# Destination rows gathered in the dense stage of a two-layer graph network, half of the centring on ScalarE

### What is the reference?

```python
h = maximum(layernorm(x), 0)                       # every node
# layer 0: messages from src rows of h, summed by dst; angle from the sums
x = x + cos(angle) * selfconn(h) + sin(angle) * lin2(segment_sum(message(h[src], edge_attr, edge_attr_8), dst))
h = maximum(layernorm(x), 0)
# layer 1: messages from src rows of h, summed by dst
m = segment_sum(message1(h[src], edge_attr), dst)
x = x + relu(linear(m))
```

### Which lines change?

- The rows of `xa` at the destinations are gathered in the first stage, into two buffers `x_d`, and stored to a table `own_tab` in DRAM; the second stage loads them from there by SyncE, one plain DMA a set, into `x_q`.
- In the first stage GpSimd's step is dealt out: half of the dense sum, one source gather (two sets ahead, before one), one own-row gather, twice a step.
- The dense centring of row groups 4 to 7 (the 128 columns from 32 on) is done by four ScalarE activations as mean minus x; the copy after the transpose takes it back by `scale=-1.0` in its Relu. VectorE keeps groups 0 to 3 and the first 32 columns of all.
- In the third stage gathers and scatters are issued in pairs of tiles, gathers 6 tiles ahead in place of 7.

```diff
     row_tab = scratch("row_tab", (T, P), i32)
+    own_tab = scratch("own_tab", (Q, P, GQ * XW))
     carry_tab = scratch("carry_tab", (T, P))
...
         i_src = two("i_src", [P, GQ], i32)
-        i_dst = four("i_dst", [P, GQ], i32)
+        i_dst = two("i_dst", [P, GQ], i32)
         i_put = four("i_put", [P, GQ], i32)
...
         x_e = two("x_e", [P, GQ * XW])
+        x_d = two("x_d", [P, GQ * XW])
         h_e = sb("h_e", [P, GQ * P])
...
         d_sq1 = sem("dense_root1_ready")
-        d_cen = sem("dense_centred")
+        d_cen = sem("dense_first_half_centred")
+        d_cna = sem("dense_second_half_centred")
         d_tr = sem("dense_h_transposed")
...
-        r_ix = sem("p2_index_copied")
+        o_ix = sem("own_index_copied")
+        o_g = sem2("own_rows_gathered")
+        o_st = sem2("own_rows_stored")
         r_px = sem("p2_put_copied")
         r_cv = [sem(f"p2_sums_loaded{i}") for i in range(4)]
-        r_g = [sem(f"p2_node_rows{i}") for i in range(4)]
+        r_g = [sem(f"p2_own_rows_loaded{i}") for i in range(4)]
         r_ln1 = sem("p2_moments1")
...
+            def own_store(q):
+                j = q.mod(2)
+                sp.wait_ge(o_g[j], q.over(2, 64, 64))
+                sp.dma_start(own_tab[q.times(1)], x_d[j][:, :]).then_inc(o_st[j], 16)
+
             def step(v, last=False, laststore=False):
...
                     p1_store(q - 2)
+                    own_store(q - 2)
...
                 sp.wait_ge(e_st[j], 16 * ((Q + 1 - j) // 2))
-
+                sp.wait_ge(o_st[j], 16 * ((Q + 1 - j) // 2))
+            sp.wait_ge(d_x1, 4 * U)
+
+            def p2_own(q):
+                k = q.mod(4)
+                wait(sp, r_x1, q.times(2, -6))
+                sp.dma_start(x_q[k], own_tab[q.times(1)]).then_inc(r_g[k], 16)
...
             def p2_sums(q):
...
             def p2_step(v):
+                if v.within(Q):
+                    p2_own(v)
                 if (v - 1).within(Q):
...
-            def gather(rows, into, width, index, signal):
+            def gather(rows, into, width, index, signal, tiles):
                 pool.sem_inc(s_turn, 1)
-                for t in range(GQ):
+                for t in tiles:
                     nc.gpsimd.indirect_dma_start(
...
-            def scatter_tile(rows, tile, index, t, signal):
+            def scatter(rows, tiles_of, index, signal, tiles):
                 pool.sem_inc(s_turn, 1)
-                nc.gpsimd.indirect_dma_start(
-                    rows, bass.IndirectOffsetOnAxis(ap=index[:, t:t + 1], axis=0), tile, None,
-                    bounds_check=N - 1, oob_is_err=False).then_inc(signal, 16)
+                for t in tiles:
+                    nc.gpsimd.indirect_dma_start(
+                        rows, bass.IndirectOffsetOnAxis(ap=index[:, t:t + 1], axis=0), tiles_of[:, t * D:(t + 1) * D], None,
+                        bounds_check=N - 1, oob_is_err=False).then_inc(signal, 16)
...
-            def p1_gather(q):
-                j = q.mod(2)
-                pool.wait_ge(e_ix, q.times(1, 1))
-                wait(pool, e_cen, q.times(1, -1))
-                wait(pool, e_scl, q.times(3, -3))
-                gather(xa, x_e[j], XW, i_src[j], e_g[j])
-
-            def dense_y(u):
+            def p1_gather(q, tiles):
+                j = q.mod(2)
+                if 0 in tiles:
+                    pool.wait_ge(e_ix, q.times(1, 1))
+                    wait(pool, e_cen, q.times(1, -1))
+                    wait(pool, e_scl, q.times(3, -3))
+                gather(xa, x_e[j], XW, i_src[j], e_g[j], tiles)
+
+            def own_gather(q, tiles):
+                j = q.mod(2)
+                if 0 in tiles:
+                    pool.wait_ge(o_ix, q.times(1, 1))
+                    wait(pool, o_st[j], q.over(2, 16))
+                gather(xa, x_d[j], XW, i_dst[j], o_g[j], tiles)
+
+            def dense_y(u, h):
                 j = u.mod(2)
-                for h in range(2):
-                    pool.wait_ge(d_h1, u.times(2, h + 1))
-                    if h == 0:
-                        wait(pool, d_sto[j], u.over(2, 16))
-                    for k in (2 * h, 2 * h + 1):
-                        a, b = 2 * k * D, 2 * (k + 1) * D
-                        ins = nc.gpsimd.tensor_tensor(yo[j][:, a:b], x1[j][:, a:b], h1[j][:, a:b], ALU.add)
-                    ins.then_inc(d_y, 1)
+                pool.wait_ge(d_h1, u.times(2, h + 1))
+                if h == 0:
+                    wait(pool, d_sto[j], u.over(2, 16))
+                for k in (2 * h, 2 * h + 1):
+                    a, b = 2 * k * D, 2 * (k + 1) * D
+                    ins = nc.gpsimd.tensor_tensor(yo[j][:, a:b], x1[j][:, a:b], h1[j][:, a:b], ALU.add)
+                ins.then_inc(d_y, 1)
...
             def centre(into, rest, rows, st, g, signal):
...
             def step(w):
                 q = At(w.i, w.c // 2, 2)
-                if w.mod(2) == 0 and (q + 1).within(Q):
-                    p1_gather(q + 1)
-                if (w - 3).within(U):
-                    dense_y(w - 3)
+                for h in range(2):
+                    if (w - 3).within(U):
+                        dense_y(w - 3, h)
+                    if (q + 2).within(Q):
+                        p1_gather(q + 2, (2 * w.mod(2) + h,))
+                    if (q - 1).within(Q):
+                        own_gather(q - 1, (2 * w.mod(2) + h,))
                 if w.mod(2) == 1 and (q + 1).within(Q):
...
-            p1_gather(At(0, 0, 2))
+            p1_gather(At(0, 0, 2), range(GQ))
+            p1_gather(At(0, 1, 2), range(GQ))
             p1_centre(At(0, 0, 2))
...
-            def p2_gather(q):
-                k = q.mod(4)
-                pool.wait_ge(r_ix, q.times(1, 1))
-                wait(pool, r_x1, q.times(2, -6))
-                gather(xa, x_q[k], XW, i_dst[k], r_g[k])
-
             def p2_scatter(q):
...
                 pool.wait_ge(r_h1, q.times(1, 1))
-                for t in range(GQ):
-                    scatter_tile(h1_all, h1[j][:, t * D:(t + 1) * D], i_put[q.mod(4)], t, r_put[j])
-
-
-            def p2_step(w):
-                if w.within(Q):
-                    p2_gather(w)
-                if (w - 4).within(Q):
-                    p2_scatter(w - 4)
-
-            pool.wait_ge(d_x1, 4 * U)
-            for w in range(4):
-                p2_step(At(0, w))
+                scatter(h1_all, h1[j], i_put[q.mod(4)], r_put[j], range(GQ))
+
+
             for j in range(2):
...
                 pool.wait_ge(d_sto[j], 16 * (U // 2))
-            with pool.Fori(1, Q // 4) as i:
+            with pool.Fori(0, Q // 4) as i:
                 for c in range(4):
-                    p2_step(At(i, c))
-            for w in range(Q - 1, Q + 4):
-                p2_step(At(0, w))
+                    p2_scatter(At(i, c))
+            p2_scatter(At(0, Q - 1))
             for j in range(2):
...
                     pool.wait_ge(m_ix, n.over(4, 1, 1))
-                wait(pool, m_ft, n.times(1, -7))
-                wait(pool, m_ss, n.times(1, -7))
-                pool.sem_inc(s_turn, 1)
-                nc.gpsimd.indirect_dma_start(
-                    h1[j][:, t * D:(t + 1) * D], None, h1_all,
-                    bass.IndirectOffsetOnAxis(ap=i_src[j][:, t:t + 1], axis=0)).then_inc(m_g[j], 16)
+                wait(pool, m_ft, n.times(1, -6))
+                wait(pool, m_ss, n.times(1, -6))
+                gather(h1_all, h1[j], D, i_src[j], m_g[j], (t, t + 1))
...
             def p3_scatter(n):
...
                     pool.wait_ge(m_px, n.over(4, 1, 1))
-                pool.wait_ge(m_o, n.times(1, 1))
-                scatter_tile(out, yo[j][:, t * D:(t + 1) * D], i_put[j], t, m_put[j])
-
-            for n in range(7):
+                pool.wait_ge(m_o, n.times(1, 2))
+                scatter(out, yo[j], i_put[j], m_put[j], (t, t + 1))
+
+            for n in range(0, 6, 2):
                 p3_gather(At(0, n, 8))
-            for n in range(8):
+            for n in range(0, 8, 2):
                 if n >= 4:
                     p3_scatter(At(0, n - 4, 8))
-                p3_gather(At(0, n + 7, 8))
+                p3_gather(At(0, n + 6, 8))
             with pool.Fori(1, (Q - 3) // 2) as i:
-                for c in range(8):
+                for c in range(0, 8, 2):
                     p3_scatter(At(i, c, 8) - 4)
-                    p3_gather(At(i, c, 8) + 7)
-            for n in range(T - 3 * GQ, T + 4):
+                    p3_gather(At(i, c, 8) + 6)
+            for n in range(T - 3 * GQ, T + 4, 2):
                 p3_scatter(At(0, n - 4, 8))
-                if n + 7 < T:
-                    p3_gather(At(0, n + 7, 8))
+                if n + 6 < T:
+                    p3_gather(At(0, n + 6, 8))
...
+            def dense_centre(u):
+                act.wait_ge(d_ln1, u.times(1, 1))
+                wait(act, d_tr, u.times(2, -2))
+                x, st = x_in[u.mod(4)], st1[u.mod(4)]
+                for k in range(GQ, GD):
```

(21 more changed lines are left out.)

### Where does the old version spend its time?

How to read it: one execution, slowest core, us unless ns; L and a number is a source line. 1 busy time by engine, 2 the same in 40 slices (tenths; PEclk the granted TensorE clock), 3 DMA queues, 4 the chain that set the end, 5 groups by cost and what they waited for, 6 DMA issues and landing times. The chain is left out here.

```text
span 2375.3 us, 51586 instructions
## 1 busy us (share of the span) xinstructions
PE 1754.5 (74%) x12130; PEld 1646.7 (69%) x12130; DVE 1821.5 (77%) x6716; ACT 1348.1 (57%) x3801; POOL 1528.5 (64%) x1632
## 2 busy tenths in 40 slices
PE   6888888888888888989885445454445777777776
PEld 2788888888888888888885444444435666666665
DVE  2799999999999999999987666666664566555564
ACT  2566666666667676767675555555552444444443
POOL 2356565656565656565647777777775777777775
PEclk9999999999999999999995555555557999999999
DMA  5455565656565655565544333333333333333332
GB/s 182 137 202 213 211 213 205 214 207 214 207 213 209 214 208 212 209 213 209 211 181 146 110 112 116 113 117 119 118 103 91 94 101 108 109 104 106 105 106 73
DMA packets 162656, 376.27 MB, mean 158 GB/s; under 512 B 42142, under 2 KB 72092, under 8 KB 162462
## 3 DMA queue, kind: packets, MB, share of 16 engines
q1 hardware_dynamic: 115582, 301.58, 36.2%
q0 software_dynamic: 47040, 74.31, 11.6%
HBM read 182.72 MB, written 200.80 MB: 161 GB/s over the span
## 5 line engine op out<-in xcount | busy, mean ns | idle before, releaser
L651 POOL TENSOR_TENSOR yo<-x,h 128x320 f32<-128x320 f32 x392 | 333.6, 873 | 373.2 <-ACT h L775 372.1
L986 PE MATMUL bank<-wp,hT 128*128 128x160 f32 x1568 | 374.2, 320 | 0.0
L775 ACT ACTIVATE h<-x,nmr,inv 128x160 f32<-128x160 f32 x784 | 342.0, 514 | 0.6 <-DVE nmr L1212 0.6
L986 PE MATMUL bank<-wp,eT 128*128 128x160 f32 x784 | 268.9, 436 | 49.8 <-ACT eR L898 43.7
L603 POOL DMA_INDIRECT x_e<-in_xa,i_src x196 | 234.9, 1199 | 98.8 <-issue 64.9
L609 POOL DMA_INDIRECT out<-yo,i_put x196 | 207.8, 1060 | 117.9 <-issue 81.6
L609 POOL DMA_INDIRECT h_all<-h,i_put x196 | 223.5, 1140 | 61.0 <-issue 59.7
L987 PE MATMUL bank<-wp,hR 128*128 128x64 f32 x1568 | 259.4, 247 | 0.0
L987 PEld LDWEIGHTS bank<-wp,hR 128*128 128x128 f32 x1568 | 255.5, 190 | 0.0
L1355 DVE SCALAR_TENSOR_TENSOR x<-bank,scl,x_all 128x160 f32<-128x160 f32 x784 | 252.4, 365 | 3.4 <-POOL yo L651 2.7
L981 PE MATMUL bank<-ident,h_e 128*128 128x128 f32 x392 | 84.5, 355 | 222.2 <-DVE hr_e L1527 221.9
(11 more groups left out here) (163 smaller groups left out, 5653.9 us busy)
## 6 DMA issues: line engine op xcount, KB each, us to landing
x_all<-in_xa SPq DMA_DIRECT2D x98, 644.0 KB, 5.1
h_all<-h SPq DMA_DIRECT2D x98, 640.0 KB, 3.3
out<-yo SPq DMA_DIRECT2D x98, 640.0 KB, 3.8
q_row<-row_tab SPq DMA_DIRECT2D x98, 256.0 KB, 3.6
sum_tab<-tot SPq DMA_DIRECT2D x49, 322.0 KB, 4.1
y_tab<-yo SPq DMA_DIRECT2D x49, 320.0 KB
x<-y_tab SPq DMA_DIRECT2D x49, 320.0 KB, 3.4
cv<-sum_tab SPq DMA_DIRECT2D x25, 322.0 KB, 3.1
```

Source lines behind the costliest of these rows:

```text
L651: ins = nc.gpsimd.tensor_tensor(yo[j][:, a:b], x1[j][:, a:b], h1[j][:, a:b], ALU.add)
L775: ins = nc.scalar.activation(h1[j][:, k * D:(k + 1) * D], x1[j][:, k * D:(k + 1) * D], ACT.Relu, bias=nmr2[j][:, k:k + 1], scale=inv2[j][: ...
L986: nc.tensor.matmul(dst_ps, main[:, t * P:(t + 1) * P], wp[:, w:w + D], start=True, stop=False)
```

### How long did it take before?

| | |
|---|---|
| median of three runs | 2385.29 us (2379.63 to 2386.63) |
| profiled execution, own time | 2377.11 us |
| its span | 2375.3 us |
| mean granted TensorE clock | 0.878 |
| busy: PE / DVE / ACT / POOL | 1754.5 / 1821.5 / 1348.1 / 1528.5 us |
| HBM | 161 GB/s over the span |

### Faster or slower?

New time over old: 0.9489, so faster.

The changed kernel takes 2262.88 us (median, 2256.09 to 2271.08) against 2385.96 us for the kernel before (four runs each): a ratio of 0.9489, interval 0.9451 to 0.9526, so 5.1% faster. The profiled execution has a span of 2254.3 us against 2375.3, 121.0 us less.

A forecast was written before the change was run, and what follows sets the result against it. The prediction took GpSimd's full queue to bound the second stage and VectorE the first. From 2385 us it took 136 us off the second and 10 off the first, none off the third: 2239, say 2240 us, range 2195 to 2305.

The forecast's parts named there:

- The second stage was forecast at 397 us: Second stage: with the gathers gone from GpSimd, 49 sets at 8.1 us take 397 us in place of 533, minus 136 us.
- an allowance of 0.8 us a set: Second stage: 8.1 us a set allowed over VectorE's 7.3, because TensorE's round trip at half clock stands closer.
- VectorE as the next limit: Second stage: GpSimd needs only 5.9 us a set without gathers, so VectorE, at 7.3 us a set, is next.
- The own gathers were forecast to fit into the first stage: First stage: two more gathers a step, 3.1 us, bring GpSimd to 11.0 us, using its 3.6 us wait for h.
- the extra store: Extra store and load of the own rows: at no cost, on DMA queues with 0.59 and 0.37 of their time busy.
- The way to slower that it named: First stage: GpSimd's late sums hold back VectorE's x1 buffers; steps grow 1.5 us to 13.5, time 2396 us; slower: 0.03.
- The gain of the first stage: First stage, 98 steps of 11.97 us: only 0.1 us a step taken as gained, minus 10 us.
- three engines stood close: First stage: GpSimd at 11.0 us, VectorE 10.9 and TensorE 10.6 stand within half a microsecond in order-bound steps.
- The third stage was forecast unchanged: Third stage: gathers and scatters go in pairs, and its time is left unchanged.

### Why was the prediction right, and where two of its steps missed?

**The main cause.** The change made the kernel 123 us faster (2385.96 to 2262.88 us) because GpSimd's queue set the second stage and half of its work left it. Before, the gathers, the scatters and the gaps between them filled GpSimd for 250.9 of 250 us (1300 to 1550 us). With the gathers put back into the second stage, and the rest of the change kept, that stage went from 390.3 to 533.6 us (532.1 us before) and the kernel took 2400.1 us. In that stage the removal is worth about 142 us. TensorE's granted clock, which rose there from 0.54 to 0.60, is not the cause: in the changed kernel with nothing but its third stage reordered it was 0.51 (1250 to 1500 us), and the second stage took 390.1 us.

**The second stage was forecast at 397 us and took 390.3.** The forecast went down the list of busy times in that stretch, took out the engine that was relieved, and let the next one set the pace with an allowance of 0.8 us a set of four tiles for a round trip to TensorE at half clock. VectorE as the next limit held: at 7.3 us a set before, it is 94% busy after, 7.5 of 8.0 us a set. The allowance was about the right size for the wrong reason. Of VectorE's 14.1 us of idle time in 250, 12.8 are a wait for ScalarE's sines (changed kernel, 1250 to 1500 us), and none of its listed waits there is for TensorE:

```profile
DVE inv_e L1592 <- ACT trig L924: 12.8, 33, 0.7
```

**The own gathers were forecast to fit into the first stage, and did.** GpSimd waited 3.6 us a step for ScalarE's h. Two gathers were priced at 3.1 us and took 2.6, with their gaps. Without them, their stores and their index copies the first stage was 4.8 us shorter, so the extra store there is cheap too. They fit in this order, dealt out between the sums: the same gathers in bursts of four ahead of the sums made the first stage 195.8 us longer and the kernel slower than before, 2466 us. The forecast counted GpSimd's microseconds and not their order, so it would have given both orders the same price. The way to slower that it named was late sums that hold back VectorE's x1 buffers, at 13.5 us a step. The bursts came to that step, but not by that way: VectorE's waits were for ScalarE and TensorE, and most of its longer busy time was in the centring beside the sums (776 to 1635 ns).

**The gain of the first stage was mis-sized: 10 us forecast, 45.8 measured.** This is the first step that missed. The prediction had VectorE setting the step and 0.6 us of centring taken off it, then gave away five sixths because three engines stood close. The centring's move alone, on the kernel before, brought 49.7 us in the first stage (1150.3 to 1100.6 us from first to last dense h) and 55 us in the time (2328.3 us); put back on VectorE in the changed kernel it cost 58.6 us. ScalarE had the time: four activations of 392 ns each, partly overlapped, raised its busy time by 0.95 us a step, to 9.2 of 11.5 us.

What limits the step after that is not settled. The first stages of three kernels lie within 5 us of each other: 1099.9 us without the own gathers; 1100.6 us with the centring's move alone, where collisions with GpSimd's sums keep VectorE busy for 685.6 of 700 us; and 1104.7 us, the changed one, where it is busy for 638.1. So it is hardly VectorE's work. TensorE has 10.3 us busy a step and 71.2 us of waits in 61 steps for the features that it transposes. Waits of the changed kernel, 400 to 1100 us:

```profile
PE bank L1111 <- DVE feat L1453: 40.7, 32, 1.6
...
PE bank L1111 <- ACT eR L833: 30.5, 31, 1.0
```

That is 10.3 + 1.2 = 11.5 us, the whole step, but in the kernel before the same two terms also give the whole step, 10.6 + 1.4 = 12.0 us. The sum shows where TensorE's time goes and not what sets it. The granted clock rose with the shorter step, from 0.98 to 1.00, and about half of the 0.5 us a step shows as shorter TensorE busy time; whether the clock helped or followed was not separated.

**The third stage was forecast unchanged, and grew by 66.6 us; this is the second step that missed.** Issuing its gathers and scatters in pairs was put at nothing, without a reason. With the third stage issued singly as before, the kernel took 2189.8 us and that stage 596.8 us. With the pairs kept and only the two lines swapped, gathers ahead of scatters, it took 2190.6 us and 596.5 us. The edit and the waits fit together so: GpSimd's queue runs in order, a pair of scatters waits for the second tile's output, one tile later than a single one, and the pair of gathers stands behind it. ScalarE and VectorE take a new set only when all four of its gathers have landed, and ScalarE waited for that once a set, 3.2 us on the mean (134.6 / 42; 0.5 us in all before). The trace of before had given a warning: GpSimd waited 16.8 us there in front of its scatters for VectorE's output, so they already stood close to their data.

The stages sum to the result: -141.8 - 45.8 + 66.6 = -121.0 us of span, where the prediction had -136 - 10 + 0 = -146. The time of 2240 us was off by 23 us only because two misses partly cancelled: 42 us more came back in the first two stages than forecast, and 67 us were lost in the third. That is luck: with the third stage as before the kernel took 2189.8 us, below the range of 2195 to 2305 us. What was right by its mechanism is the largest term, the second stage.

### What carries over to other kernels?

Before moving work to an engine with enough idle time, ask at which point of its program it goes: on GpSimd's in-order queue the order of issue was worth 203 us in the first stage's case and 72 us in the third's, with the same instructions. On a queue that gathers and scatters, put what others will need soon ahead of what itself waits for data. Here VectorE was 95% busy in the first stage with TensorE close behind at 88%, and work taken off it still came back nearly in full (0.54 us a step off the centring's row, 49.7 us in 98 steps). Add the stages up one by one before trusting a total: here two errors of opposite sign hid in it.

### What did the runs show of the hardware?

**Some VectorE instructions wait out GpSimd's sums.** In the kernel before, VectorE's selector (two inputs from SBUF) takes 1756 ns on the mean in 400 to 1100 us, and in the changed one 681 ns with the same shape. One case of before, VectorE's timeline (start, duration):

```profile
615.18 2.23 DVE L1382 TENSOR_TENSOR same<-q_row,f_dst 128x512 f32<-128x512 int32 x1
617.33 0.66 DVE L1355 SCALAR_TENSOR_TENSOR x<-bank,scl,x_all 128x160 f32<-128x160 f32 x2
```

and GpSimd's at the same time:

```profile
615.16 1.69 POOL L651 TENSOR_TENSOR yo<-x,h 128x320 f32<-128x320 f32 x2
617.41 1.68 POOL L651 TENSOR_TENSOR yo<-x,h 128x320 f32<-128x320 f32 x2 [0.56 <-ACT h L775]
```

GpSimd's two sums start 0.02 us earlier and end at 616.85; the selector ends at 617.41, 0.56 us later, a little less than the 0.68 us that it takes when free. That the next sums start at 617.41 too is no evidence: they waited for ScalarE's h, which ended at 617.34. In the changed kernel the half centring runs into the sums in every fourth step (1.02 to 1.04 us; 0.68 to 0.73 in the others, seen from 500 to 660 us). VectorE

```profile
603.54 1.02 DVE L1354 TENSOR_TENSOR hb<-x_all,st 128x512 f32<-128x512 f32 x1
```

beside GpSimd

```profile
602.33 1.68 POOL L678 TENSOR_TENSOR yo<-x,h 128x320 f32<-128x320 f32 x2 [0.89 <-ACT h L786]
```

It ends 0.55 us after the sum has. The delay goes the other way too: where a half centring and the row behind it (0.68 and 0.42 us) started just after two sums (545.62 and 545.58 us), the sums took 2.60 us in place of 1.68. Rows that take one input from PSUM, such as x<-bank, last 364 or 365 ns in both kernels whatever GpSimd does.

The Trainium skill, "SBUF — State Buffer", section "SBUF: two separate sides", says of the port pair that the two engines share: "The shared pair is an exclusive lock, not a bandwidth split", taken among others by a VectorE instruction with two SBUF inputs against a GpSimd instruction that reads SBUF. The traces agree, by the 0.56 and 0.55 us above. No run here took the lock itself away, so what it is worth in a stage wasn't isolated; in two kernels with the same centring it made no difference that shows: with the selector at 1963 ns (without own gathers) the first stage was 1100.6 us, with it at 681 ns (with them) 1104.7 us.
